# Preact convolution chain: a PSUM bank for the second convolution's half block, weight split on VectorE, early first uses

### What is the reference?

```python
B = x.shape[0]                                   # x: (16, 32, 256, 256) f32, group-normalised
gap = x.mean(axis=(2, 3))
h = jax.nn.relu(gap @ w_c1.T)
coeff = softmax((h @ w_c2.T).reshape(B, 32, 4) / 30.0, axis=2)
w1, w2, w3 = assemble(weight1), assemble(weight2), assemble(weight3)   # einsum('boe,eoc->boc')
out = _dyn_conv(_dyn_conv(_dyn_conv(x, w1), w2), w3)
# layer 0: x = x + that;  layer 1: x = x + (spectral convolution of _gn(x))
```

### What was edited?

For the second convolution (n = 1) the half block of every sample goes to `prep_ps`, a bank that the coefficients use earlier, and in the loop its chunk 0 no longer waits for the half block's bank. GpSimd writes the mixed weights as one f32 tile; VectorE makes the two f16 parts from it when it installs them, and the installation of the third convolution's weights moves from behind the last step into it. In the opening, eight of the 32 statistics of the first sample are taken ahead of the norms, and a first use of GpSimd's all-reduce and of its tensor_scalar, and of ScalarE's Sqrt and Exp, is made on spare tiles.

```diff
-        w_next = [sb(f"w_next{n}", [P, 2, MW], f16) for n in range(3)]
+        w_sum = [sb(f"w_sum{n}", [P, MW]) for n in range(3)]
...
-                pe.wait_ge(emptied, (count if first else count - 1) + 1)
-                r, s0, dst = ring[n], slot * CHUNK, bank[n][t % 2]
+                pe.wait_ge(emptied, (count if first and (n != 1 or isinstance(count, int)) else count - 1) + 1)
+                r, s0, dst = ring[n], slot * CHUNK, prep_ps if n == 1 and t == NCH - 1 else bank[n][t % 2]
...
+            nc.scalar.activation(spare_exp[:], sumsq[:], ACT.Sqrt).then_inc(sq_done, 1)
+            act.wait_ge(sq_done, 4)
             act.wait_ge(mx_done, 1)
             nc.scalar.activation(norms[:], maxsq[:], ACT.Sqrt).then_inc(ach, 1)
             act.wait_ge(zeroed, 1)
+            act.wait_ge(ach, 1)
+            nc.scalar.activation(spare_exp[:], norms[:], ACT.Exp, scale=0.0).then_inc(ach, 1)
...
+            EARLY = 8
+            for k in range(EARLY):
+                first_stats(k)
             dve.wait_ge(ach, 1)
...
-                    first_stats(k - 2)
+                    first_stats(EARLY + k - 2)
...
-            for k in range(16, 32):
+            for k in range(EARLY + 16, 32):
...
-            def install(n, all_done, k):
+            def install(n, all_done, k, nb):
 
                 dve.wait_ge(w_mixed[n], k)
                 dve.wait_ge(conv_done[n], all_done + CREDIT)
-                nc.vector.tensor_copy(w_now[n][:], w_next[n][:]).then_inc(w_ready[n], 1)
+                chain(nc.vector.tensor_copy(w_now[n][:, 0], w_sum[n][:]), nb)
+                nc.vector.tensor_tensor(w_now[n][:, 1], w_sum[n][:], w_now[n][:, 0], ALU.subtract).then_inc(w_ready[n], 1)
...
-                slot, src = t % SLOTS, bank[n - 1][t % 2]
+                slot, src = t % SLOTS, prep_ps if n == 2 and t == NCH - 1 else bank[n - 1][t % 2]
...
-                             NCH - 1: (install, 0, n0 + NCH, k2), NCH: (install, 1, n0 + NCH, k2)}.get(t)
+                             NCH - 1: (install, 0, n0 + NCH, k2, nb), NCH: (install, 1, n0 + NCH, k2, nb),
+                             NCH + 1: (install, 2, n0 + NCH, k2, nb)}.get(t)
...
-                install(2, n0 + NCH, k2)
...
+            nc.gpsimd.memset(spare_sum[:], 0.0).then_inc(rings_zeroed, 1)
+            pool.wait_ge(rings_zeroed, 1)
+            nc.gpsimd.partition_all_reduce(spare_max[:], spare_sum[:], P, bass.bass_isa.ReduceOp.max).then_inc(rings_zeroed, 1)
+            pool.wait_ge(rings_zeroed, 2)
...
-            pool.wait_ge(rings_zeroed, 1)
+            pool.wait_ge(rings_zeroed, 3)
+            nc.gpsimd.tensor_scalar(spare_max[:], spare_sum[:], 1.0, 0.0, ALU.mult, ALU.add).then_inc(rings_zeroed, 1)
+            pool.wait_ge(rings_zeroed, 4)
...
-                link(nc.gpsimd.tensor_tensor(mixed[:, 0:1], mixed[:, 0:1], mixed[:, 1:2], ALU.add), pb)
-                m = mixed[:, 0].rearrange("p a o -> p (a o)")
-                link(nc.gpsimd.tensor_scalar(w_next[n][:, 0], m, 1.0, None, ALU.mult), pb)
-                nc.gpsimd.tensor_tensor(w_next[n][:, 1], m, w_next[n][:, 0], ALU.subtract).then_inc(w_mixed[n], 1)
+                part = lambda e: mixed[:, e].rearrange("p a o -> p (a o)")
+                nc.gpsimd.tensor_tensor(w_sum[n][:], part(0), part(1), ALU.add).then_inc(w_mixed[n], 1)
```

More of the change, by code:

```diff
@@ L95, in build_convs @@
         sumsq = sb("sumsq", [P, 3])
+        spare_sum = sb("spare_sum", [P, 3])
+        spare_max = sb("spare_max", [P, 3])
+        spare_exp = sb("spare_exp", [P, 3])
         maxsq = sb("maxsq", [P, 3])
@@ L495, in _, with first_stats @@
             nc.vector.memset(dev[:, 0:1], 0.0).then_inc(zeroed, 1)
+            def first_stats(k):
+                if k % 8 == 0:
+                    dve.wait_ge(first_in[k // 8], 16)
+                return nc.vector.bn_stats(bn0[:, k, :], first[:, k // 4, (k % 4) * 512:(k % 4 + 1) * 512])
+            EARLY = 8
+            for k in range(EARLY):
+                first_stats(k)
             dve.wait_ge(ach, 1)
@@ L502, in _ @@
             link(nc.vector.tensor_scalar(alpha[:], alpha[:], WSCALE, None, ALU.mult))
[L504 to L508, removed]
             for k in range(18):
@@ L636, in _ @@
             take_coeff(0, nb0)
-            install(0, 0, 1)
+            install(0, 0, 1, nb0)
             step(0, 0, edges=True)
-            install(1, 0, 1)
+            install(1, 0, 1, nb0)
             step(0, 1, edges=True)
-            install(2, 0, 1)
+            install(2, 0, 1, nb0)
             before = nb0 + dk[0]
```

### What does the profiler show before the change?

How to read it: one execution, slowest core, us unless ns; L and a number is a source line. 1 busy time by engine, 2 the same in 40 slices (tenths; PEclk the granted TensorE clock), 3 DMA queues, 4 the chain that set the end, 5 groups by cost and what they waited for, 6 DMA issues and landing times. The chain is left out here.

```text
span 4563.3 us, 121171 instructions
## 1 busy us (share of the span) xinstructions
PE 4290.7 (94%) x40114; PEld 2692.3 (59%) x40114; DVE 2746.9 (60%) x4426; ACT 3289.3 (72%) x6225; POOL 1805.4 (40%) x2099
## 2 busy tenths in 40 slices
PE   4999999999999999999999999999578877999999
PEld 2555555555555555555555555555477777888887
DVE  4555555565555655555555555655589965665555
ACT  3888888888888888888888888888588876333333
POOL 4465564655556465564655556465200000000000
PEclk9999999999999999999999999999799988999999
DMA  5877787787787777877787787777899978999999
GB/s 145 195 186 182 192 199 179 187 196 179 182 194 185 193 186 183 194 198 177 186 194 181 182 195 185 193 184 184 285 353 344 345 278 347 396 404 408 407 405 386
DMA packets 676836, 1092.21 MB, mean 239 GB/s; under 512 B 117521, under 2 KB 548401, under 8 KB 616561
## 3 DMA queue, kind: packets, MB, share of 16 engines
q1 hardware_dynamic: 675952, 1090.82, 83.0%
q10 hardware_dynamic: 768, 0.26, 0.0%
HBM read 763.44 MB, written 327.43 MB: 239 GB/s over the span
## 5 line engine op out<-in xcount | busy, mean ns | idle before, releaser
L370 PE MATMUL bank<-ring_B,w_now 128*64 128x512 f16 (+1 forms) x14283 | 3081.2, 376 | 50.3 <-ACT ring_B L312 23.9
L370 PE MATMUL bank<-ring_A,w_now 128*64 128x512 f16 (+1 forms) x14283 | 3081.8, 376 | 0.0
L370 PEld LDWEIGHTS bank<-ring_B,w_now 128*64 128x64 f16 x14283 | 1541.9, 109 | 1477.6 <-issue 45.3
L370 PEld LDWEIGHTS bank<-ring_A,w_now 128*64 128x64 f16 x14283 | 1541.7, 109 | 26.1
L593 DVE SCALAR_TENSOR_TENSOR ring_A<-bank,ring_A 128x512 f16<-128x512 f32 (+1 forms) x1027 | 696.6, 678 | 1125.1 <-ACT ring_A L438 1112.8
L308 ACT COPY ring_B<-ring_A 64x516 f32<-64x516 f32 x1590 | 988.2, 622 | 517.0 <-DVE ring_A L593 434.1
L310 ACT COPY ring_B<-ring_A 64x516 f32<-64x516 f32 x1059 | 658.5, 622 | 12.2
L743 POOL TENSOR_TENSOR ring_A<-xn,ring_A 128x512 f16<-128x512 f32 x515 | 582.7, 1131 | 94.5 <-POOL xn L741 93.9
L438 ACT ACTIVATE ring_A<-bank 128x512 f16<-128x512 f32 (+1 forms) x1027 | 598.3, 583 | 18.8 <-PE bank L370 14.5
L1469 DVE SCALAR_TENSOR_TENSOR i_ot<-i_ob,i_bias_bc,i_xt 128x512 f32<-128x512 f32 x512 | 363.7, 747 | 288.2 <-DMA i_xt<-x 177.3
L1414 PE MATMUL i_ob<-i_back,i_u 128*128 128x256 f32 x2048 | 528.3, 380 | 7.7 <-ACT i_u L1440 4.4
(11 more groups left out here) (160 smaller groups left out, 4459.9 us busy)
## 6 DMA issues: line engine op xcount, KB each, us to landing
f_xt<-x SPq DMA_DIRECT2D x128, 1024.0 KB, 7.1
i_xt<-x SPq DMA_DIRECT2D x128, 1024.0 KB, 16.2
out<-i_ot SPq DMA_DIRECT2D x128, 1024.0 KB, 14.1
st_in_A<-in_x SPq DMA_DIRECT2D x65, 1024.0 KB, 7.4
st_in_B<-in_x SPq DMA_DIRECT2D x65, 1024.0 KB, 7.7
x_in_A<-in_x SPq DMA_DIRECT2D x324, 192.0 KB, 3.9
res_A<-in_x SPq DMA_DIRECT2D x324, 192.0 KB, 5.2
res_B<-in_x SPq DMA_DIRECT2D x324, 192.0 KB, 5.0
```

The lines of the kernel that those rows point to most:

```text
L370: last = nc.tensor.matmul(dst[64 * half:64 * half + 64, 0:nb * IMG], w_now[n][:, w, 64 * dx:64 * dx + 64], r[side][:, kind, s0:s0 + nb, dx ...
```

### What were the times without the change?

| | us |
|---|---|
| median of 3 runs (lowest to highest) | 4566.07 (4565.12 to 4571.3) |
| profiled execution: time, span | 4565.17, 4563.3 |
| busy PE / DVE / ACT / POOL | 4290.7 / 2746.9 / 3289.3 / 1805.4 |
| PE busy in 0 to 71 us | 17.76 |
| PE busy in 71 to 255 us (184 us) | 178.74 |
| PE busy in 310 to 3100 us (2790 us) | 2756.36 |

### What happened to the run time?

Run time went down by 0.75%.

The changed kernel takes 4530.68 us (median of 4, 4529.91 to 4538.69) beside 4565.59 us before (median of 4): ratio 0.9925, 95% interval 0.9913 to 0.9938, 0.75% faster. The span of the profiled execution fell from 4563.3 to 4528.8 us.

| stretch, us | before | after | difference |
|---|---|---|---|
| to the first convolution | 70.8 | 56.2 | -14.6 |
| convolutions, first to last matmul start | 3145.7 | 3125.2 | -20.5 |
| spectral layer | 1346.8 | 1347.4 | +0.6 |

The account below looks back on a forecast made before the run. The prediction took the serial chain to the first weights to bound the opening and TensorE the convolutions, where only its waits can be won: 4566 - 13 (opening) - 20 (sample boundaries) = 4533 us, range 4518 to 4550 us.

Parts of the forecast that it names:

- First use of a tensor_scalar on GpSimd: Opening: 7.5 us before GpSimd's first tensor_scalar, read as first-use cost, move into idle time by a spare operation: -7.4 us.
- Table load ahead of the exponential: Opening: the 1.28 us table load before the exponential moves into idle time by a spare operation: -1.3 us.
- Eight statistics moved ahead of the norms: Opening: eight of sixteen statistics (9.59 us) behind the transposes move to where VectorE waits: at most 4.8 us, taken as -3.5 us.
- doubt about the landing of the first input: Opening: if the first input lands late, the eight moved statistics win less than 4.8 us; hence -3.5 us.
- Splitting off the path to the first weights: Opening: GpSimd's two splitting instructions (0.70 and 0.55 us) leave the path, a little VectorE work enters: -1 us.
- one wait of TensorE, for the memset of the half block: Sample boundaries: TensorE's 12.5 us wait for this memset falls once the half block has its own bank.
- the two listed waits (23.9 and 12.5 us): Sample boundaries: TensorE's waits for the B ring and the half block's memset; 20 of 36 us won, some returning as waits.
- The strongest way to be slower: Third weights' installation inside the last step delays low parts 1.5 us at 16 boundaries, first uses only move: about 4580 us; slower 0.03.

### Why was the prediction right, and where its reasons were not?

The forecast was 4533 us (4518 to 4550); 4530.68 us was measured. It had 13 us from the opening and 20 us from the convolutions; the profile shows 14.6 and 20.5 us. The main cause in each stretch is one displacement: GpSimd's first-use cost out of the opening's serial chain (7.2 us), and GpSimd's splitting of the weights out of its chunks, which with an earlier installation on VectorE is worth 15 to 17 us in the convolutions: with either of the two taken back alone they last 16.8 or 14.8 us longer.

The opening, term by term:
- First use of a tensor_scalar on GpSimd, forecast 7.4 us, was 7.2 us. Without the spare tensor_scalar alone, GpSimd starts 7.23 us after its input is written and the first convolution moves to 61.4 us. The cost doesn't vanish: the spare operation starts at 26.39 us after 10.13 us without a releaser, in time that nobody needs. The Trainium skill, GPSIMD Engine Reference, section 2.1 Instruction dispatch, gives about 6 us without a visible instruction for the first call of a freshly loaded GpSimd routine; this trace shows the kind of cost, larger, and for a plain tensor_scalar. Whether it is the same cost no run here shows.
- Table load ahead of the exponential: forecast 1.3 us, was 1.3 us (input to exponential 1.37 us before, 0.03 us after).
- Eight statistics moved ahead of the norms: forecast 3.5 us and at most 4.8 us, with doubt about the landing of the first input. With no statistics ahead, all else as changed, the first convolution came at 59.2 us, 3.0 us later than in the changed kernel (56.2 us) and 4.6 us later than in runs with the same opening whose first input landed at about 11 us (54.6 us). The doubt was half right: the input landed at 13.0 us and the eight ended at 17.86 us, later than the norms. What made that harmless was a wait that the prediction did not see: before, VectorE's first operation on the norms, 128x3 elements, lasted 3.73 us, until GpSimd's memsets of the rings ended. Without the eight that operation lasted 5.00 us and ended 0.02 us after the last memset; the statistics use the time in which the norms can't be used. The Trainium skill, SBUF — State Buffer, section Who interferes with whom, says that VectorE's tensor_scalar, copy and cast can contend with GpSimd for a shared port pair, and that the engine which issues first holds it for its whole instruction. The trace agrees that VectorE waits for GpSimd, and goes further: the operation began at 11.21 us, inside the first of four memsets, and ended with the last one (16.19 us), not with the first (12.20 us).
- Splitting off the path to the first weights: forecast 1 us; put back on GpSimd alone, the way from the aggregate of the first sample's statistics to the first convolution is 1.24 us longer (16.99 against 15.75 us).
- The spare all-reduce and the spare Sqrt, for which the forecast counted nothing, make the norms ready 3 us earlier, but these are not needed before the statistics are done. What counts is that GpSimd's memsets end 2 us earlier (16.27 us, against 18.31 us without the two). Without the two the aggregate starts at 40.84 us, against 38.7 to 40.4 us in the runs that keep both, later where the first input lands later. The two items share one gain: the aggregate came 4.9 us earlier (45.34 us before, 40.44 us after), 4.5 us with the eight statistics and not these two, and 1.9 us with these two and not the statistics. With it the terms add up to the 14.6 us measured (7.2, 1.3, 4.9 and 1.2 us).

The convolutions: the size was right and one reason wrong. The prediction took one wait of TensorE, for the memset of the half block, to fall with the bank of its own. It falls, but brings nothing: with the bank alone taken back, 12.5 us of that wait return and the kernel takes 4529.22 us, its convolutions 3125.1 us against 3122 to 3126 us with the bank. Without the bank TensorE waits 0.78 us at a boundary for the memset; with it, 0.68 us a little later for ScalarE's copies. The step that failed is adding the two listed waits (23.9 and 12.5 us) as if each could be won by itself: at a boundary of the changed kernel the wait that ends later sets the cost. The prediction did expect some of the 36 us to return as the next wait in line, and the 0.68 us are that wait; but it took 20 us of them without working out how many, so that 20.5 us came of it is in part luck.

How far the rule carries is open. With the half blocks' zero rows written by VectorE in place of ScalarE, which shortens ScalarE's chain, the convolutions took 3115.8 us with the bank and 3118.8 us without it; by the rule the bank was then to be worth 7 to 12 us. The wait for the bank was also shorter there, 0.38 us.

The late chain was GpSimd's before. With the two splitting instructions alone back on GpSimd, bank and all else as changed, the kernel takes 4547.97 us, the convolutions are 16.8 us longer, and a boundary waits 1.98 us (2.22 us before, 0.68 us after). Some 4.6 us of the 16.8 us lie in the first 50 us of the convolutions, where 350 matmuls run in place of 392; an estimated 1.5 us of these go to TensorE's clock, which after a wait of 2.73 us for a late chunk is granted at the lower of its two levels (1.2 GHz) for 14 matmuls. The kernel before shows the same drop, the changed kernel does not.

The strongest way to be slower was also misjudged. The installation of the third weights inside the last step was feared as a hold of 1.5 us at each boundary. The opposite holds: put back behind the last step, the kernel takes 4544.98 us, since TensorE then waits 1.22 us for those weights at a boundary, and the convolutions are 14.8 us longer. The split and this move need each other: the splitting on GpSimd with the move leaves the convolutions at 3142.0 us, the splitting on VectorE without the move at 3140.0 us, both at 3125 us.

One account doesn't close by the list of waits: the listed waits at a boundary fell by 1.5 us, 23 us over 15 boundaries, and the first 50 us won 4.8 us more by the count of matmuls (348 to 392), yet the stretch won 20.5 us. Some 7 us came back as gaps too short for the list. The starts of the matmuls show most of them: in the changed kernel the first three chunks of the third convolution start 0.29, 0.27 and 0.12 us late behind a boundary, within 0.05 to 0.13 us of the end of ScalarE's last copy into the B ring for them; in the kernel before, the last two of the three are not late. So ScalarE's copies come next in line. That fits a run in which 0.07 us more between ScalarE and VectorE, in most of the operations that write the low part, made the convolutions 19 us longer. No run took ScalarE's chain away as a whole.

### What carries over to other kernels?

Waits of one engine that lie a few microseconds apart need not be a sum to be won, as here 12.5 us of them were worth nothing: find the chain that is latest there, look at the starts of the instructions for gaps that a list of waits leaves out, and test each part of a change by taking it back alone. A first use cost its time once in these runs, wherever it stood, so put it where nothing waits; an operation that is moved to another engine may need a new place in that engine's order, and is worth less without it (4544.98 against 4530.68 us here). What seems left is ScalarE's chain at the boundary and the first transfer in the opening: with the zero rows of the half blocks written by VectorE in place of ScalarE, and the scaling of the expert weights in the opening on ScalarE in place of VectorE, the kernel takes 4515.42 us, 0.9894 of the time before (0.9877 to 0.9910).

### What did the runs show of the hardware?

- The order of two waits ahead of an instruction matters: with the wait that ends last put second in place of first, VectorE started 0.10 us in place of 0.03 us after ScalarE's end. With that in most of the operations in which VectorE writes the low part, over 16 samples, the convolutions took 3134.8 us in place of 3115.8 us.
- Small VectorE operations on SBUF beside GpSimd ones can last until these end: 128x3 elements 5.00 us beside memsets, a 128x192 cast 1.13 us beside a two-input GpSimd instruction, against 0.15 us and 0.26 us where GpSimd was idle. It is not always VectorE that waits: such a cast that began 0.01 us after a two-input GpSimd instruction lasted 0.25 us, and the GpSimd instruction 1.93 us in place of 1.82 us.
- GpSimd's first tensor_scalar cost 7.2 us when it came late in the opening, and 10.1 to 11.6 us as a spare operation between 26 and 29 us, while the first inputs were being loaded. Why it was longer there wasn't tried.
- TensorE's granted clock fell to its lower level (1.2 GHz) for 14 matmuls after a wait of 2.7 us in the first 25 us of the convolutions, in the kernel before and in the one with the weights split on GpSimd; matmuls were then listed with 0.63 us in place of 0.38 us.
